# Four residual graph layers on one core: new orders of work on every engine and a new placement in PSUM

## The edit

No instruction is added, removed or changed in what it computes, apart from the bank that a tile lies in. The five lists are ordered anew, the uses of the PSUM banks are dealt out anew, and the start of the turn is set at another place in some lists, so that a delay in them changes by one. Parts of the setup move to other turns and places. The lists SETUP, which count the setup's signals, follow the new orders and are left out here.

```diff
...
         IN_BANK = [
-            [("adjT2", 1), ("axD", 4), ("selT0", 2), ("pE2", 5), ("attT1", 3), ("count2", 1)],
-            [("attT2", 4), ("sqA", 1), ("tE", 5), ("count0", 1), ("aggE", 5)],
-            [("count3", 2), ("attT3", 4), ("h012E", 5), ("val1", 3), ("adjT0", 1), ("adjT3", 1),
-                ("val3", 3), ("pairA2", 1), ("h3B", 2), ("outD", 4), ("attT0", 3), ("pE3", 5),
-                ("pB1", 2)],
-            [("pB2", 3), ("h3E", 5), ("edge1", 2), ("pairA3", 1), ("pE1", 5), ("zT", 3)],
-            [("aggB", 3), ("wa", 2), ("adjT1", 1), ("gin", 3), ("h012B", 2), ("tB", 2)],
-            [("offsets", 2), ("aggA", 2), ("sumA", 1), ("pairA1", 1), ("z", 3), ("pB0", 2)],
-            [("xTD", 4), ("val2", 3), ("edge0", 2), ("rowsA", 1), ("xTB", 2), ("wT", 1), ("selT1",
-                2), ("val0", 2), ("x2", 3)],
-            [("pB3", 3), ("xTE", 5), ("offk", 2), ("pairA0", 1), ("pE0", 5), ("count1", 1)],
+            [("xTE", 5), ("selT1", 2), ("z", 3), ("val1", 2), ("count1", 1)],
+            [("pB3", 3), ("xTD", 4), ("val2", 3), ("edge1", 2), ("xTB", 2), ("h012B", 2), ("pE3",
+                5), ("attT0", 3), ("val0", 2), ("count2", 1)],
+            [("adjT0", 0), ("h3E", 5), ("adjT3", 1), ("wT", 1), ("aggE", 5), ("attT2", 3), ("attT3", 3)],
+            [("wa", 2), ("offsets", 2), ("edge0", 2), ("val3", 3), ("axD", 4), ("pairA3", 1), ("tB", 2), ("pB1", 2)],
+            [("pB2", 3), ("count3", 2), ("h012E", 5), ("pairA0", 1), ("pE0", 5), ("adjT2", 0), ("attT1", 3)],
+            [("aggB", 3), ("selT0", 2), ("rowsA", 1), ("pairA1", 1), ("pE2", 5)],
+            [("sumA", 1), ("tE", 5), ("pairA2", 1), ("h3B", 2), ("outD", 4), ("zT", 3), ("x2", 3)],
+            [("aggA", 2), ("offk", 2), ("sqA", 1), ("adjT1", 0), ("gin", 3), ("pE1", 5), ("count0", 1), ("pB0", 2)],
         ]
         BANK_OF = {use: k for k, uses in enumerate(IN_BANK) for use, _ in uses}
...
 
             def turn(t):
+                t.once(load_adj, 0)
+                t.run(load_xrA, 1)
+                t.once(load_weights, 1)
+                t.run(keep_xB, 2)
                 t.run(load_xA, 0)
+                t.run(store, 5)
                 t.once(load_a, 0)
-                t.run(load_xrA, 1)
-                t.run(store, 5)
-                t.run(keep_xB, 1)
-                t.once(load_adj, 0)
-                t.once(load_weights, 0)
 
             turns(sp, turn)
...
             def turn(t):
+                t.run(rstd_A, 2)
+                t.run(rstd_Z, 3)
+                t.once(numbers, 0)
+                t.once(no_edge_E, 4)
+                t.run(rstd_D, 4)
                 t.once(loops_E, 2)
-                t.run(power_A, 1)
-                t.run(rstd_A, 2)
-                t.once(triangles, 1)
-                t.once(no_edge_E, 3)
-                t.run(rstd_Z, 3)
-                t.run(rstd_D, 4)
                 t.run(rstd_C, 3)
-                t.once(numbers, 0)
                 t.run(rstd_B, 2)
                 t.run(rstd_E, 5)
+                t.once(triangles, 1)
+                t.run(power_A, 0)
 
             turns(pool, turn)
...
                 t.run(pT_B2, 3)
-                t.once(count3, 2)
-                t.once(transpose_att2, 4)
+                t.once(transpose_adj0, 0)
                 t.run(agg_B0, 3)
                 t.run(pT_B3, 3)
                 t.run(agg_B1, 3)
-                t.once(offsets, 2)
-                t.once(transpose_att3, 4)
+                t.once(project_a, 2)
                 t.run(agg_B2, 3)
                 t.run(agg_B3, 3)
-                t.once(project_a, 2)
+                t.once(count3, 2)
+                t.once(offsets, 2)
                 t.run(agg_A0, 2)
                 t.run(agg_A1, 2)
                 t.run(transpose_xE, 5)
                 t.once(fetch_offsets, 2)
                 t.run(scale_xD, 4)
+                t.once(edge_values2, 3)
                 t.run(sum_A, 1)
+                t.once(fetch_counts0, 2)
+                t.once(fetch_counts1, 2)
                 t.run(h012_E, 5)
-                t.once(edge_values1, 3)
                 t.run(h3_E, 5)
                 t.run(squares_A, 1)
-                t.once(transpose_adj0, 1)
-                t.once(transpose_adj1, 1)
-                t.once(edge_values2, 3)
-                t.once(fetch_counts0, 2)
-                t.once(transpose_adj2, 1)
+                t.once(edge_values3, 3)
+                t.once(transpose_sel0, 2)
+                t.run(ax_D0, 4)
                 t.once(transpose_adj3, 1)
-                t.once(fetch_counts1, 2)
-                t.run(ax_D0, 4)
-                t.once(edge_values3, 3)
+                t.once(transpose_sel1, 2)
                 t.run(t_E, 5)
-                t.once(transpose_sel0, 2)
                 t.run(ax_D1, 4)
                 t.run(rows_A, 1)
+                t.once(transpose_adj1, 0)
                 t.run(gin0, 3)
                 t.run(pair_A0, 1)
                 t.run(pair_A1, 1)
                 t.run(gin1, 3)
                 t.run(pair_A2, 1)
                 t.run(transpose_xB, 2)
+                t.run(pT_E0, 5)
                 t.run(pair_A3, 1)
                 t.run(z_C, 3)
+                t.run(pT_E1, 5)
+                t.once(count0, 1)
+                t.run(h3_B, 2)
+                t.run(h012_B, 2)
                 t.once(transpose_w, 1)
-                t.run(h012_B, 2)
-                t.run(h3_B, 2)
-                t.once(count0, 1)
-                t.run(pT_E0, 5)
-                t.run(pT_E1, 5)
+                t.run(agg_E0, 5)
                 t.run(t_B, 2)
                 t.run(out_D, 4)
+                t.run(pT_E2, 5)
+                t.run(pT_E3, 5)
                 t.once(transpose_att0, 3)
-                t.once(transpose_sel1, 2)
-                t.run(pT_E2, 5)
-                t.run(agg_E0, 5)
+                t.run(agg_E1, 5)
                 t.once(edge_values0, 2)
-                t.run(agg_E1, 5)
-                t.run(pT_E3, 5)
+                t.once(edge_values1, 2)
+                t.run(agg_E2, 5)
+                t.once(transpose_adj2, 0)
+                t.once(transpose_att1, 3)
+                t.once(transpose_att2, 3)
                 t.run(zT_C, 3)
-                t.once(count1, 1)
-                t.run(agg_E2, 5)
-                t.once(transpose_att1, 3)
+                t.once(transpose_att3, 3)
+                t.run(agg_E3, 5)
                 t.run(pT_B0, 2)
-                t.once(count2, 1)
                 t.run(x2_C, 3)
                 t.run(pT_B1, 2)
-                t.run(agg_E3, 5)
+                t.once(count1, 1)
+                t.once(count2, 1)
 
             turns(pe, turn)
...
-                t.once(select_rows0, 1)
-                t.once(weigh_x, 1)
-                t.once(select_rows1, 1)
                 t.run(stats_B, 2)
                 t.run(dots_A0, 0)
                 t.run(dots_A1, 0)
-                t.once(outside2, 2)
                 t.run(y_A, 1)
+                t.once(no_edge_B, 0)
+                t.once(edge_ranks, 1)
                 t.run(mean_A, 0)
-                t.once(outside3, 2)
-                t.once(edge_ranks, 1)
+                t.once(split_rest0, 1)
+                t.once(row_minimum2, 2)
                 t.run(centre_A, 0)
+                t.once(past_table3, 2)
                 t.once(past_table0, 1)
                 t.run(square_A, 0)
-                t.once(edge_numbers, 0)
                 t.run(bn_A, 1)
                 t.run(sumsq_A, 0)
-                t.once(row_minimum1, 2)
-                t.once(split_high, 1)
+                t.once(split_middle, 1)
                 t.run(variance_A, 0)
+                t.run(join_A, 1)
+                t.once(edge_numbers, 0)
                 t.run(gain_B, 2)
-                t.once(no_edge_B, 0)
-                t.run(join_A, 1)
+                t.once(past_table1, 1)
+                t.run(shift_A, 0)
+                t.once(past_table2, 1)
+                t.run(high_A, 0)
                 t.once(match_edges0, 1)
-                t.run(shift_A, 0)
-                t.once(split_rest0, 1)
-                t.once(normal_rows0, 2)
-                t.run(high_A, 0)
+                t.run(rest_A0, 0)
+                t.run(offset_B, 2)
                 t.once(bias_row0, 1)
-                t.run(offset_B, 2)
-                t.run(rest_A0, 0)
-                t.once(row_minimum2, 2)
-                t.once(split_middle, 1)
                 t.run(middle_A, 0)
+                t.once(outside3, 2)
+                t.once(match_edges1, 1)
+                t.run(rest_A1, 0)
+                t.run(low_A, 0)
+                t.run(L_E0, 4)
+                t.run(L_E1, 4)
+                t.once(normal_rows1, 2)
+                t.once(row_minimum3, 2)
+                t.run(M_E0, 4)
+                t.once(split_rest1, 1)
+                t.run(M_E1, 4)
+                t.run(L_E2, 4)
+                t.run(L_E3, 4)
                 t.once(outside0, 1)
-                t.run(rest_A1, 0)
```

(193 more changed lines are left out.)

## The computation

```python
# layer 0: pair scores normed over the whole graph, softmax over rows, weighted sum of x
e = (x @ a_i)[:, :, None] + (x @ a_j)[:, None, :]
e = (e - mean) * rsqrt(var + eps) * adj + adj;  e = where(e >= 0, e, 0.2 * e)
x = LN(x + sigmoid(softmax(e, axis=1) @ x))
# layer 1: attention, then a GIN step
h = x @ Wp + bp;  scores = leaky(h @ a_src + (h @ a_dst).T), masked by adj
h_gat = relu(LN((softmax(scores) * adj) @ h))
z = relu(LN(((1 + eps) * h_gat + adj @ h_gat) @ W1 + b1))
x = LN(x + relu(z @ W2 + b2 + h_gat))
# layer 2: A depends on adj and a table of edge values only, so it is made once
x = LN(x + (A * I) @ (x @ W[0]) + (A * (1 - I)) @ (x @ W[1]) + bias)
# layer 3: attention as in layer 1, with elu
h = x @ W3;  x = LN(x + elu(softmax(leaky(...), masked by adj) @ h))
```

## The kernel as it stood

| what | value |
|---|---|
| median of three runs | 1213.48 us |
| profiled execution, its own time | 1216.8 us |
| span of its trace | 1214.8 us |
| busy: PE / DVE / ACT / POOL | 1110.8 / 1083.8 / 1016.1 / 431.0 us |
| granted TensorE clock, mean | 0.966 |
| first 40 us: PE / DVE / ACT busy | 19.63 / 26.33 / 13.64 us |
| 40 to 80 us: PE / DVE / ACT busy | 31.76 / 33.97 / 16.89 us |
| 80 to 120 us: PE / DVE / ACT busy | 33.70 / 32.10 / 28.13 us |
| 1160 us to the end: PE / DVE / ACT busy | 30.28 / 17.79 / 26.44 us |
| starts of rirA (once a turn) in the middle | 590.90, 625.14, 659.38, 693.67 us |
| starts of rirA in the first turns | 11.94, 41.15, 76.64, 110.82, 144.85 us |

### Its profile

How to read it: one execution, slowest core, us unless ns; L and a number is a source line. 1 busy time by engine, 2 the same in 40 slices (tenths; PEclk the granted TensorE clock), 3 DMA queues, 4 the chain that set the end, 5 groups by cost and what they waited for, 6 DMA issues and landing times. The chain is left out here.

```text
span 1214.8 us, 29110 instructions
## 1 busy us (share of the span) xinstructions
PE 1110.8 (91%) x7721; PEld 913.0 (75%) x7752; DVE 1083.8 (89%) x4214; ACT 1016.1 (84%) x2581; POOL 431.0 (35%) x800
## 2 busy tenths in 40 slices
PE   4788899999999999999999999999999999999863
PEld 3456688777777888777877888777877888778753
DVE  6887899999999999999999999999999999997543
ACT  3456789999999999999899999999999999998654
POOL 3022343333434433333434433333434433333311
PEclk8599999999999999999999999999999999999986
DMA  2000001000111001001111011001111011000000
GB/s 74 27 18 27 27 28 36 24 28 26 35 35 35 31 30 35 19 26 33 35 35 35 26 35 35 17 26 35 35 35 35 26 35 35 18 27 28 18 9 18
DMA packets 59459, 35.95 MB, mean 30 GB/s; under 512 B 3872, under 2 KB 54816, under 8 KB 59424
## 3 DMA queue, kind: packets, MB, share of 16 engines
q1 hardware_dynamic: 59424, 35.54, 9.5%
HBM read 18.75 MB, written 8.39 MB: 22 GB/s over the span
## 5 line engine op out<-in xcount | busy, mean ns | idle before, releaser
L434 POOL TENSOR_TENSOR lnve_Z<-lnmv_Z,consts 128x4 f32<-128x4 f32 x32 | 39.1, 1222 | 302.9 <-DVE lnmv_Z L1098 302.9
L752 PE MATMUL ps<-hE,pTE 128*128 128x128 f32 x1024 | 132.8, 278 | 0.0
L680 PE MATMUL ps<-xsA,pA 128*128 128x128 f32 x1024 | 124.7, 281 | 8.3 <-ACT xsA L1557 8.3
L680 PEld LDWEIGHTS ps<-xsA,pA 128*128 128x128 f32 x1024 | 118.9, 195 | 13.7 <-ACT xsA L1557 13.7
L752 PE MATMUL ps<-hB,pTB 128*128 128x128 f32 x1024 | 125.1, 275 | 0.0
L752 PEld LDWEIGHTS ps<-hE,pTE 128*128 128x128 f32 x1024 | 122.5, 193 | 1.6
L812 PE MATMUL ps<-att_j,xD 128*128 128x512 f32 x256 | 123.3, 605 | 0.0
L769 PE MATMUL ps<-gin_j,hgat 128*128 128x512 f32 x256 | 121.6, 599 | 0.0
L752 PEld LDWEIGHTS ps<-hB,pTB 128*128 128x128 f32 x1024 | 119.5, 192 | 0.1
L1118 DVE SCALAR_TENSOR_TENSOR wE<-ps,hE,y2E 128x512 f32<-128x512 f32 x128 | 92.0, 745 | 24.5 <-ACT y2E L1579 18.7
L1547 ACT ACTIVATE pA<-vA,nmA,rirA 128x512 f32<-128x512 f32 x128 | 104.8, 819 | 3.0 <-DVE vA L1247 3.0
(11 more groups left out here) (237 smaller groups left out, 3031.2 us busy)
## 6 DMA issues: line engine op xcount, KB each, us to landing
xA<-in_x_dram SPq DMA_DIRECT2D x32, 256.0 KB, 2.8
xrA<-in_x_dram SPq DMA_DIRECT2D x32, 256.0 KB, 3.0
xrB<-xB SPq DMA_DIRECT2D x32, 256.0 KB, 2.2
out_dram<-xout SPq DMA_DIRECT2D x32, 256.0 KB, 2.2
adj_i<-in_adj_dram SPq DMA_DIRECT2D x1, 1024.0 KB, 8.0
a<-in_L_gnn_a_dram SPq DMA_DIRECT2D x2, 64.0 KB, 4.6
w_sb<-in_L_gnn_W_dram SPq DMA_DIRECT2D x2, 64.0 KB, 5.6
l2w<-in_L_gnn_W_dram SPq DMA_DIRECT2D x2, 64.0 KB, 4.9
```

What stands on the lines that cost most here:

```text
L680: last = mm(at("aggA")[:, i * P:(i + 1) * P], pA[:, j, i * P:(i + 1) * P], xsA[:, j], start=(j == 0), stop=(j == NT - 1))
L752: last = mm(at("agg" + n)[:, i * P:(i + 1) * P], att[n]["pT"][:, i, j], att[n]["h"][:, j, 0:P], start=(j == 0), stop=(j == NT - 1))
```

## Measured

Faster: a run takes 1.2% less time than it did.

| | before | changed |
|---|---|---|
| median | 1215.22 us (4 runs) | 1201.18 us (1199.39 to 1202.12, 4 runs) |
| ratio | | 0.9884, 95% interval 0.9862 to 0.9906 |
| profiled execution: own time / span | 1216.8 / 1214.8 us | 1201.41 / 1199.5 us |
| busy PE / DVE / ACT / POOL | 1110.8 / 1083.8 / 1016.1 / 431.0 us | 1115.1 / 1082.1 / 1012.0 / 405.5 us |
| granted TensorE clock, mean | 0.966 | 0.971 |

The starts of rirA, once a turn, split the 15.3 us between the two spans: 11.6 us are won by the eighth start, 5.2 us in the 24 turns behind it, and the drain gives 1.5 us back.

What follows compares the result with a forecast made beforehand. The prediction took TensorE and VectorE together to bound the middle of the run. It summed 1213.5 - 12 (middle) + 5 (start) = 1206.5 us and predicted 1207 us, with 8 chances in 10 for 1188 to 1225 us.

Steps and rivals of the forecast that it cites:

- 12 us won in the middle: Middle of the run: shorter waits save 0.4 us a turn over 30 turns, 12 us less.
- 5 us lost at the start: Start: later first product on VectorE, partly made up by setup parts no longer waiting for weights; 5 us more.
- TensorE's waits for spA, znC and xsA: Middle turns: TensorE waits 0.5, 0.33 and 0.2 us, about 1.05 us a turn, which the new lists shorten.
- the first reason given: VectorE's list: low_A, which writes spA, comes before L_E0; its 0.75 us exceeds TensorE's 0.5 us wait.
- VectorE's own idle time: Middle turns: about 1.2 us a turn; the loop through both engines gives way only as far as this shrinks.
- adjacency and weights go ahead of xA and a: Start, order of loads: both are issued first, so VectorE's first product, at 7.71 us, moves back some 11 us.

## Afterwards

### Why the prediction came near, and which steps failed

The forecast was 1207 us, faster, as a sum of 12 us won in the middle and 5 us lost at the start. The kernel took 1201.18 us. The direction held; both terms of the sum were wrong, and a third was missing. That the forecast came within 6 us is luck: the middle gave 5 us and not 12, the start cost next to nothing, and the fill, which the prediction left out, gave 10 to 12.

**The main cause.** The new order of the steps, together with the banks of the steps, carries the gain: alone, with the setup parts kept in their old turns, it took the kernel from 1214.77 to 1203.38 us (ratio 0.9898). The setup moved alone gave 2.8 us (1211.99 us, ratio 0.9977). Order and banks were not tried apart. A part of the order is known by name: the exponentials of layer 0 and the reciprocal behind them made sooner brought the unchanged rest to 1206.54 us (ratio 0.9932).

**The middle: the mechanism was misplaced and the size too large.** The prediction took TensorE's waits for spA, znC and xsA, three tiles that VectorE and ScalarE make for it, 1.05 us a turn, as what the change would win back, and put 0.4 us a turn over 30 turns on it. The turn fell from 34.24 to 34.03 us, which is 5.2 us over the 24 turns behind the eighth start. The three waits did go, and new ones took the place of nearly half of them: 9.4 us in nine turns before, 4.4 us after. But the turn did not fall for that reason. With low_A, the step that writes spA, alone put ahead of L_E0 on VectorE, which was the first reason given, TensorE's wait for spA went away, others grew by as much, and the kernel stayed where it was (1216.97 against 1214.60 us, ratio 1.0004). With exp_A2 alone moved ahead of norm_Z on ScalarE the kernel took 1208.70 us (ratio 0.9948): VectorE's wait of 0.29 us for euE went away, TensorE waited 9.8 us in nine turns, and the turn fell to 34.01 us, as long as the changed kernel's. Two kernels with the same turn thus have TensorE waiting 9.8 and 4.4 us, and VectorE 8.4 and 8.3 us. So in these kernels it is VectorE's list that sets the length of a turn; TensorE, though busy for 97% of the time, follows. The prediction had named VectorE's own idle time as the limit, but took it for a brake on TensorE's gain and not for the place where the gain comes from. In the changed kernel VectorE's largest wait is the one for rirA, 0.6 us a turn.

**The start: the list was misread.** The prediction said that adjacency and weights go ahead of xA and a, and that VectorE starts 11 us later. The diff places the weights with a 1, in the second turn; only the adjacency goes ahead. The first product started at 8.10 instead of 7.71 us, and the first rirA at 12.62 instead of 11.94 us. The term of +5 us had no ground. A look at the number behind the name would have shown it.

**The fill: the term that was missing.** The eighth start of rirA came 11.6 us sooner. The medians bear it out: of the 14.0 us between them the middle has 5.2 and the drain takes 1.5 back, which leaves an estimate of 10.3 us for the fill. In the first turns the loop has not all stages yet. In the fifth VectorE is busy for 25.8 us, in a full turn for 32.8, so a chain is open there that the full loop hides: VectorE waited 2.8 us for xA, which can't be loaded anew until ScalarE has made xsA from the old one. In the changed kernel it waited 1.2 us, and the turn fell from 34.03 to 30.90 us. With the exponentials and the reciprocal alone made sooner the wait was gone, and the turn took 31.75 us.

The granted clock averaged 0.95 in that turn before and 1.00 after, but it is not the main reason. With the new order and the setup in its old turns the clock was 0.95 as well, the wait for xA was gone, and the turn took 31.87 us. With only the setup moved the clock was 1.00, the wait was 2.4 us, and the turn took 33.22 us. The clock can add to the wait: in the two kernels whose order ahead of xA is nearly the old one and whose clock stayed at 1.00, the wait was 0.8 and 1.7 us and the turn 31.74 and 32.38 us. The first of them has 22 matmuls, whose results nobody reads, added in TensorE's waits of the fourth and fifth turn, the second has low_A alone moved. Each of these figures comes from one trace. The median with the added matmuls was 1209.41 us (ratio 0.9952); why it fell by 5.4 us is not explained.

The fourth turn, 2.8 us shorter, has no such wait before or after. Each half of the change alone left its clock at 0.95 and gave 0.3 to 0.8 us; both together had 1.00. Whether the clock or the two orders together did it stays open.

**What one trace can't tell.** The kernel before and the one with added matmuls have the same program up to the third start of rirA, and yet reached it at 76.64 and 74.08 us, with a mean clock of 0.74 and 0.94 in the second turn. So most of the 2.8 us by which the changed kernel was ahead there (73.84 us) may be the luck of the profiled execution. The Trainium skill (TensorE: Matmul & The Clock Gate, What's actually happening) says that the same kernel meets the switch of the clock at different points from run to run; these two traces agree.

**The drain** gave back 1.5 us, from the last start of rirA to the end (144.5 to 146.1 us). Why was not tried.

### What to carry to other kernels

Where two engines are both busy for over 95% of a turn, the waits of the one that is busiest by the sum do not show which one bounds: take one wait away on each, alone, and see which of them shortens the turn. Here one wait of 0.5 us taken from TensorE came back as others and gave nothing, and 0.3 us taken from VectorE's gave 0.23 us a turn. Fill and drain are to be read turn by turn, with a mark that comes once a turn: of the 15.3 us between the two spans 11.6 lay ahead of the eighth mark, where stages that are not yet there leave waits open that the full loop hides.

### What the runs showed of the hardware

In the fill the granted clock fell behind a short wait of TensorE in some executions, and not in others. The timeline of the kernel before, in its fifth turn:

```profile
127.08 0.65 PE L524 MATMUL ps<-ident,znC 128*128 128x128 f32 x4 [2.62 <-ACT znC L1500]
...
129.01 1.91 PE L531 MATMUL ps<-w_sb,zT 128*128 128x128 f32 x8
```

The same place in the kernel with low_A alone moved, behind a wait of the same length:

```profile
127.45 0.65 PE L524 MATMUL ps<-ident,znC 128*128 128x128 f32 x4 [2.62 <-ACT znC L1500]
...
129.21 1.05 PE L531 MATMUL ps<-w_sb,zT 128*128 128x128 f32 x8
```

In the first, the clock averaged 0.70 in 127 to 130 us and 0.73 in 130 to 133 us, that is, a part of each was spent at 1.2 GHz instead of 2.4; in the second it stayed at 1.00, and the eight matmuls took 1.05 us, as in the middle of the run. The Trainium skill (TensorE: Matmul & The Clock Gate, What's actually happening) names these two levels, and the trace, at 0.50 or 1.00 wherever a stretch lies within one level, agrees. Five traces have this wait of 2.62 us in the fifth turn; behind it the clock fell in two (the kernel before, and exp_A2 alone moved) and stayed at 1.00 in three (the setup alone moved, the exponentials and the reciprocal of layer 0 sooner, low_A alone moved). With matmuls of no use put into that wait it stayed too, and the turn was 2.3 us shorter, but one such trace does not show that they were the reason.

TensorE's busy time in 700 us rose from 678.0 to 688.5 us with as many instructions, at the same clock of 1.00 and with the same mean lengths (605 and 609 ns, 281 and 281 ns, 278 and 279 ns over the whole run, in the three costliest groups that both pages show). By the counts and mean lengths of the groups the records add up to about 1458 and 1464 us, over twice the busy time. So they overlap, and they overlapped less in the kernel in which TensorE waited less.
